# State-space stage: softplus remainder formed on TensorE, router's small steps on GpSimd

### Which function is being tuned?

```python
dt = softplus(einsum('blr,dr->bld', dt, dt_proj_w) + dt_proj_b)   # 256 channels, per position
dA = exp(dt[..., None] * A)                                       # 16 states per channel
dBu = (dt * u)[..., None] * Bm[:, :, None, :]
h = scan: h[l] = dA[l] * h[l-1] + dBu[l]
y = einsum('blds,bls->bld', h, Cm) + u * D
...
logits = -dist2(x, keys) + x @ rw.T + rb                          # 16 experts
topv, topi = top_k(logits, 4)
w = softmax(topv)
```

### What was edited?

The remainder is no longer formed on GpSimd. ScalarE forms w = e + 1; TensorE adds -w, 1 and ln w in one PSUM accumulation; VectorE takes the smaller of that and 0, adds e, and adds the relu. GpSimd keeps only the product dt u. Of the router, the subtraction of the largest logit, the mask (now a subtraction and a comparison), the masking and scaling of the weights, the count of the mask and the row indices go to GpSimd; VectorE writes the sorted slots straight into the row that is sent, and a DMA writes the row numbers that VectorE copied there. The row sent grows from 136 to 140 elements. The order changes on all four engines.

```diff
+            def softplus_rest(bb):
+                pe.wait_ge(sp_one, bb + 1)
+                nc.tensor.matmul(rest_ps, neg_ident, sp_w, start=True, stop=False)
+                nc.tensor.matmul(rest_ps, one_b[0:1, :], one_b[0:1, :].unsqueeze(1).to_broadcast([1, HALF * SEQ // P, P]),
+                                 start=False, stop=False)
+                pe.wait_ge(sp_ln, bb + 1)
+                nc.tensor.matmul(rest_ps, ident, sp_l, start=False, stop=True).then_inc(sp_sum, 1)
...
                 sum_states(b, j, 0, read)
-                sum_states(b, j, 1)
                 if has_next:
                     dt_proj(b + 1)
+                sum_states(b, j, 1)
+                sum_states(b, j, 2)
                 if has_prev:
                     transpose_x3(b - 1)
-                sum_states(b, j, 2)
+                if has_next:
+                    softplus_rest(b + 1)
                 sum_states(b, j, 3)
                 sum_states(b, j, 4)
-                if has_second:
-                    in_proj_u(b + 2, 0)
-                sum_states(b, j, 5)
                 if routes:
                     pe.wait_ge(yg_done, HALF * b + 1)
                     if j == 0:
                         find_logits(r)
                     else:
                         find_ranks(r)
+                if has_second:
+                    in_proj_u(b + 2, 0)
+                sum_states(b, j, 5)
                 if has_second:
...
+                act.wait_ge(sp_exp, bb + 1)
+                nc.scalar.activation(sp_w, sp_e, ACT.Copy, bias=1.0).then_inc(sp_one, 1)
             def softplus_ln(bb):
-                act.wait_ge(sp_back, bb + 1)
-                nc.scalar.activation(sp_w, sp_w, ACT.Ln).then_inc(sp_ln, 1)
+                act.wait_ge(sp_one, bb + 1)
+                nc.scalar.activation(sp_l, sp_w, ACT.Ln).then_inc(sp_ln, 1)
...
                 decays(b, j, 3)
-                if has_prev:
-                    store_x3t(b - 1, 1 - j, r if j == 0 else r + 1)
                 if has_next:
                     softplus_exp(b + 1, 1 - j)
                 decays(b, j, 4)
-                decays(b, j, 5)
                 if has_next:
                     softplus_ln(b + 1)
+                if has_prev:
+                    store_x3t(b - 1, 1 - j, r if j == 0 else r + 1)
+                decays(b, j, 5)
                 decays(b, j, 6)
                 decays(b, j, 7)
                 if has_next:
...
-            def cap_ln(bb):
-                dve.wait_ge(sp_ln, bb + 1)
-                nc.vector.tensor_tensor(sp_w, sp_w, sp_t, ALU.min).then_inc(sp_capped, 1)
+            def cap_rest(bb):
+                dve.wait_ge(sp_sum, bb + 1)
+                nc.vector.scalar_tensor_tensor(rest_ps, rest_ps, 0.0, sp_e, ALU.min, ALU.add).then_inc(sp_capped, 1)
+            def step_size(bb, j):
+                dve.wait_ge(sp_capped, bb + 1)
+                nc.vector.tensor_tensor(dt_s[j], rest_ps, dt_s[j], ALU.add).then_inc(dt_done, 1)
...
-            def below_largest(r):
+            def fill_top(r):
                 dve.wait_ge(route_step, ROUTE * r + 2)
-                nc.vector.tensor_tensor(weight, logits[:, :, 0:EXPERTS], top8[:, :, 0:1].to_broadcast([P, RT, EXPERTS]),
-                                        ALU.subtract).then_inc(route_step, 1)
                 nc.vector.memset(top8[:, :, TOP:], FOUND).then_inc(route_step, 1)
             def take_largest(r):
-                wait_apart(dve, route_step, ROUTE * r + 4)
+                wait_apart(dve, route_step, ROUTE * r + 3)
                 for i in range(RT):
                     last = nc.vector.match_replace(found[:, i, :], top8[:, i, :], logits[:, i, :], TAKEN)
                 last.then_inc(route_step, 1)
-            def find_mask(r):
+            def weight_sum(r):
+                dve.wait_ge(side_step, SIDE * r + 4)
+                nc.vector.tensor_reduce(w_sum, chosen, AX.X, ALU.add).then_inc(route_step, 1)
+            def invert_sum(r):
                 dve.wait_ge(route_step, ROUTE * r + 5)
-                nc.vector.tensor_tensor(mask, found[:, :, 0:EXPERTS], logits[:, :, 0:EXPERTS],
-                                        ALU.not_equal).then_inc(route_step, 1)
-            def masked_weight(r):
-                dve.wait_ge(route_step, ROUTE * r + 6)
-                dve.wait_ge(rexp_done, r + 1)
-                nc.vector.tensor_tensor(chosen, mask, weight, ALU.mult).then_inc(route_step, 1)
-            def weight_sum(r):
-                dve.wait_ge(route_step, ROUTE * r + 7)
-                nc.vector.tensor_reduce(w_sum, chosen, AX.X, ALU.add).then_inc(route_step, 1)
-            def invert_sum(r):
-                dve.wait_ge(route_step, ROUTE * r + 8)
                 nc.vector.reciprocal(w_sum, w_sum).then_inc(route_step, 1)
-            def store_weight(r):
-                dve.wait_ge(route_step, ROUTE * r + 9)
-                nc.vector.tensor_tensor(weight_all[:, bass.ds(RT * r, RT), :], chosen,
-                                        w_sum.unsqueeze(2).to_broadcast([P, RT, EXPERTS]), ALU.mult).then_inc(route_step, 1)
             def store_slots(r):
                 dve.wait_ge(rank_full, r + 1)
                 nc.vector.tensor_tensor(slot1, rank_ps, mask, ALU.mult).then_inc(route_step, 1)
+                nc.vector.tensor_tensor(slot1_all[:, bass.ds(RT * r, RT), :], rank_ps, mask, ALU.mult).then_inc(route_step, 1)
                 nc.vector.tensor_reduce(mask_new, mask.rearrange("p t e -> p e t"), AX.X, ALU.add).then_inc(route_step, 1)
             def sort_slots(r):
-                dve.wait_ge(route_step, ROUTE * r + 12)
-                nc.vector.tensor_tensor(mask_sum, mask_sum, mask_new, ALU.add).then_inc(route_step, 1)
-                nc.vector.tensor_copy(slot1_all[:, bass.ds(RT * r, RT), :], slot1).then_inc(route_step, 1)
-                for i in range(RT):
-                    last = nc.vector.max(slots[:, i, :], slot1[:, i, :])
-                last.then_inc(route_step, 1)
-            def fill_rows(r):
-                dve.wait_ge(route_step, ROUTE * r + 15)
+                wait_apart(dve, route_step, ROUTE * r + 9)
                 if not (isinstance(r, int) and r == 0):
                     wait_apart(dve, sent, PER_PAIR * r)
-                nc.vector.tensor_copy(pay[:, :, D:D + TOP], slots[:, :, 0:TOP]).then_inc(route_step, 1)
-                nc.vector.tensor_copy(pay[:, :, D + TOP:], rows_c[:, bass.ds(RT * r, RT), :]).then_inc(route_step, 1)
-                nc.vector.tensor_scalar(pay_i, slots[:, :, 0:TOP], -1.0, None, ALU.add).then_inc(route_step, 1)
+                for i in range(RT):
+                    last = nc.vector.max(pay[:, i, D:D + SLOTS], slot1[:, i, :])
+                last.then_inc(route_step, 1)
...
                 times_c(b, j, 0)
                 if has_prev:
                     residual(b - 1)
-                if odd:
-                    find_mask(r)
                 scan(b, j, 1)
                 times_c(b, j, 1)
+                if sends and j == 0:
+                    sort_slots(r - 1)
+                scan(b, j, 2)
                 if has_prev:
                     normalise(b - 1)
-                if sends and j == 0:
-                    fill_rows(r - 1)
-                scan(b, j, 2)
-                if odd:
-                    masked_weight(r)
                 times_c(b, j, 2)
+                scan(b, j, 3)
+                times_c(b, j, 3)
                 if odd:
                     weight_sum(r)
-                scan(b, j, 3)
+                scan(b, j, 4)
+                if has_next:
+                    cap_rest(b + 1)
+                gated(b, j, 0)
+                if has_next:
+                    step_size(b + 1, 1 - j)
+                times_c(b, j, 4)
                 if odd:
                     invert_sum(r)
-                times_c(b, j, 3)
-                scan(b, j, 4)
-                gated(b, j, 0)
-                if odd:
-                    store_weight(r)
-                times_c(b, j, 4)
-                if has_next:
-                    cap_ln(b + 1)
                 scan(b, j, 5)
                 times_c(b, j, 5)
-                scan(b, j, 6)
-                times_c(b, j, 6)
                 if even:
                     biased_logits(r)
-                if odd:
-                    store_slots(r)
-                scan(b, j, 7)
+                scan(b, j, 6)
                 if even:
                     largest(r)
                 if odd:
-                    sort_slots(r)
+                    store_slots(r)
+                times_c(b, j, 6)
+                if even:
+                    fill_top(r)
+                scan(b, j, 7)
                 times_c(b, j, 7)
-                if even:
-                    below_largest(r)
...
-            def log_rest(bb):
-                wait_apart(pool, sp_exp, bb + 1)
-                nc.gpsimd.tensor_scalar(sp_w, sp_e, 1.0, 1.0, ALU.mult, ALU.add).then_inc(sp_one, 1)
-                wait_apart(pool, sp_one, bb + 1)
```

(182 more changed lines are left out.)

2 lines of the change are left out of this document (removed).

### What did one profiled run look like?

The page is one execution under the profiler, slowest core; times in us unless marked ns, Lnnn a source line. Parts: engine busy times, 40 slices in busy tenths (PEclk is TensorE's granted clock), DMA queues, the critical chain, the costliest instruction groups (busy, mean ns, idle before and its releaser), DMA issues. The chain is left out here.

```text
span 3493.3 us, 63823 instructions
## 1 busy us (share of the span) xinstructions
PE 2881.6 (82%) x17851; PEld 2249.4 (64%) x17946; DVE 2445.8 (70%) x4773; ACT 1919.1 (55%) x4808; POOL 1784.8 (51%) x1502
## 2 busy tenths in 40 slices
PE   6899989889889999957777777777776389999975
PEld 4666666666678888846555555555554289999961
DVE  3666665666624334349999999999999667777767
ACT  3655565665644444447666666656665145555543
POOL 1111111111135435448899999898999534444431
PEclk9999898999999999979899999888998699999997
DMA  8222222332000000023333323333433422222235
GB/s 237 82 81 81 80 83 63 88 92 81 1 1 1 0 0 0 0 110 126 141 119 139 149 116 140 147 119 116 154 133 116 138 72 62 63 65 63 64 99 178
DMA packets 261188, 314.17 MB, mean 90 GB/s; under 512 B 23519, under 2 KB 230507, under 8 KB 252816
## 3 DMA queue, kind: packets, MB, share of 16 engines
q1 hardware_dynamic: 244240, 278.90, 24.1%
q0 software_dynamic: 16896, 34.64, 2.9%
HBM read 192.80 MB, written 113.31 MB: 88 GB/s over the span
## 5 line engine op out<-in xcount | busy, mean ns | idle before, releaser
L890 PE MATMUL ps<-arena,cst 128*128 128x256 f32 x2048 | 569.4, 427 | 238.0 <-DVE arena L1531 237.3
L890 PEld LDWEIGHTS ps<-arena,cst 128*128 128x128 f32 x2048 | 416.4, 211 | 373.9 <-DVE arena L1531 314.8
L2013 POOL TENSOR_TENSOR arena<-arena 128x1024 f32<-128x1024 f32 x256 | 598.5, 2360 | 25.7 <-DVE ps L1521 17.8
L1521 DVE TENSOR_TENSOR_SCAN ps<-ps,arena 128x1024 f32<-128x1024 f32 x256 | 585.5, 2287 | 24.4 <-POOL arena L2013 22.2
L1302 ACT ACTIVATE arena<-ps,arena 128x128 f32<-128x128 f32 x1088 | 311.6, 370 | 320.0 <-PE ps L1006 320.0
L2102 POOL DMA_INDIRECT results<-arena x272 | 272.4, 1001 | 317.0 <-DVE arena L1809 192.0
L1241 ACT ACTIVATE ps<-arena 128x255 f32<-128x255 f32 x1024 | 426.1, 462 | 0.8
L1909 POOL TENSOR_TENSOR qT<-arena 128x512 fp32r<-128x512 f32 x64 | 81.5, 1274 | 584.7 <-ACT arena L1071 584.7
L1077 ACT ACTIVATE arena<-ps,arena 128x128 f32<-128x128 f32 (+1 forms) x1024 | 347.2, 429 | 20.9 <-DVE arena L1357 20.9
L1006 PE MATMUL ps<-arena 128*128 128x128 f32 x2176 | 294.1, 278 | 40.4 <-DVE arena L1785 38.6
L1357 DVE TENSOR_REDUCE arena<-ps 128x4 f32<-128x512 f32 (+1 forms) x256 | 245.0, 957 | 114.8 <-PE ps L677 106.0
(11 more groups left out here) (211 smaller groups left out, 5471.1 us busy)
## 6 DMA issues: line engine op xcount, KB each, us to landing
arena<-bc_rows SPq DMA_DIRECT2D x64, 2048.0 KB, 7.9
gathered<-arena SPq DMA_DIRECT2D x130, 544.0 KB, 6.4
arena<-gathered SPq DMA_DIRECT2D x272, 68.0 KB
arena<-results SPq DMA_DIRECT2D x16, 1024.0 KB, 5.6
results<-arena POOLq DMA_INDIRECT x272
arena<-L_attn_x SPq DMA_DIRECT2D x32, 128.0 KB, 2.1
x_tok<-arena SPq DMA_DIRECT2D x32, 128.0 KB, 2.0
late<-x_tok SPq DMA_DIRECT2D x16, 256.0 KB, 2.7
```

The costliest lines, as they stand in the source:

```text
L890: last = nc.tensor.matmul(y_ps[h], ident, hc[q % RING_OUT][:, s, :], start=False, stop=quad == QUADS - 1 and s == SG - 1)
L1521: nc.vector.tensor_tensor_scan(dA_ps[q % 2].rearrange("p s l -> p (s l)"), dA_ps[q % 2].rearrange("p s l -> p (s l)"), dBu[q % RING_IN].re ...
L2013: nc.gpsimd.tensor_tensor(dBu[q % RING_IN], b_all[j][:, SG * quad:SG * (quad + 1), :], du_s[:, h, :].unsqueeze(1).to_broadcast([P, SG, SEQ ...
```

### How long did it take before?

| | |
|---|---|
| median of 3 runs | 3487.33 us (3486.54 to 3487.39) |
| profiled execution, its own time | 3495.14 us |
| its span in the trace | 3493.3 us |
| PE / VectorE / ScalarE / GpSimd busy | 82% / 70% / 55% / 51% |
| state-space stage | about 1520 to 2740 us of the span |
| VectorE there, 1900 to 2100 us | 188.5 of 200 us busy |

### What did the forecast say?

VectorE was taken to bound the state-space stage: about 6 us less per pair, in some 14 of 16 pairs 84 us, less 2 given back by the last routing: 3404 us, 8 in 10 between 3365 and 3445.

### Did it help?

Faster: a run takes 3.0% less time than it did.

The changed kernel takes 3386.91 us (median of 4 runs, 3367.26 to 3395.07), against 3486.93 us for the kernel before in the same comparison: a ratio of 0.9696, 95% interval 0.966 to 0.9731, 100 us less.

What follows compares the result with a forecast made beforehand.

Steps and rivals of the forecast that it cites:

- VectorE's time sets the pace: State-space stage: VectorE is the pacing engine, busy 188.5 of 200 us, about 71 of the 76 us per pair of batches.
- The small steps are long because GpSimd's multiplies hold them up: Router steps on VectorE: at most 64 elements, yet 1.97, 1.77 and 1.40 us, read as held up by GpSimd's long multiplies.
- 10.5 us taken off, 3 us added per pair: VectorE per pair: router steps 8.7 us and two caps go; cap and sum 2.8, second small product 0.2 come; net 7.5 less.
- GpSimd would nearly bind: GpSimd per pair: loses 10 us, gains about 2; needs some 61 us and 4 of issue gaps, next to VectorE's 64.
- 1.5 us more waiting per pair: State-space stage: allowance for added waiting, as TensorE waits for the logarithm ahead of the fourth sum, which VectorE's gating needs.
- The way to lose: TensorE's wait for the logarithm delays gating, then decays: 5 us in each of 32 batches, 160 against 105 saved, 3542 us.
- The last routing gives back 2 us: Last routing, after the final pair: more hops between engines give back 2 us of the saving.

### Why was the prediction right but for one step?

It forecast 3404 us, within 3365 to 3445 us (its terms add up to 3405); the kernel took 3386.91 instead of 3486.93. The sum was too cautious by 17 us. The times per pair of batches below are averages over thirteen whole pairs.

**VectorE's time sets the pace: right.** This is the main cause of the 100 us. In the state-space stage VectorE works 63.8 us per pair of batches instead of 70.7, with its waiting at 4.6 instead of 4.9 us, and the pair takes 68.4 us instead of 75.6. With five router steps put back on VectorE alone, the kernel took 3467.61 us, some 80 of the 100 us gone, although those steps handle at most 64 elements each.

**The small steps are long because GpSimd's multiplies hold them up: right.** The three dearest took 1.4 to 1.97 us on average for 16 or 64 elements. One of them, 1.77 us on average, took 0.16 us at the end of the stage, where no multiply ran beside it. In a test of this alone, 128 extra copies of 16 elements lasted 1.16 us each in the stage from SBUF and 0.175 us from PSUM, at the same places, and the kernels took 3484.05 and 3392.69 us. The assumption that goes with it, that a step is held for at most the rest of one GpSimd instruction, is wrong: with the subtraction of the largest logit back on VectorE, it lasted 5.1 us in seven of sixteen pairs, across two multiplies of 2.3, and halving the multiplies didn't shorten the copies. The prediction didn't rest on that, since it took the steps' lengths as the trace of before had them.

**10.5 us taken off, 3 us added per pair: right.** The steps taken off come to 10.2 us over the thirteen pairs. The cap and the sum measured 0.69 and 0.68 us, forecast at 0.7 each from a step of half the size, and the second small product (the ranks times the mask, written to a second place) 0.20, together 2.9. The net is 7.2 us, forecast at 7.5. VectorE's busy time fell by a little less, 6.9 us.

**GpSimd would nearly bind: right in kind.** It was forecast at 61 us of work per pair and measured at 59.8. How near the limit is, the run with the softplus remainder back on GpSimd shows: 3496.87 us, slower than the kernel before, with GpSimd working 70.6 of 76.9 us and VectorE waiting 13.0. So the two halves of the change are not additive. Moving the router's steps is worth the gain only since the softplus left GpSimd, and the softplus' move makes room but takes no work off VectorE (a cap and a sum of 2.7 us per pair for two caps of 1.8).

**1.5 us more waiting per pair: the step that failed.** "I allow 1.5 us more waiting per pair" was the term for TensorE's wait for the logarithm, on which VectorE's gating depends. VectorE's waiting fell by 0.3 us instead. New are waits of 0.7 us per pair for the remainder, 0.9 for GpSimd's reciprocal root of the normalisation and 0.3 for the decays, and the wait for the sums ahead of the gating is 1.7 instead of 1.5. Against that stand the waits for GpSimd's products (1.2 us per pair) and for the logarithm (0.6), which are gone, and 0.6 less waiting for TensorE's other results. The term was 1.8 us too high, 25 us in 14 pairs; the fall in busy time of 6.9 us instead of 7.5 took 9 us back. That leaves 16 to 17 us, which is the miss. With 7.2 us per pair instead of 6 and its 14 pairs, the saving in the stage would have come to 101 us; it measured 100.

**The way to lose: it didn't come.** It would have taken 5 us in each of 32 batches. The remainder was waited for 16 times in 23 batches, 0.6 us at the longest.

**The last routing gives back 2 us: right in size.** It gave back 1.3. From the last product with C to the first copy of the expert stage it is 73.5 us instead of 72.2. The last pair's steps now stand behind 16 sends in GpSimd's queue and are 22 us late, but the row they feed had to wait for those sends before, too, 17.2 us.

The new order of the steps was not tried on its own. It came along in the run with the five router steps back on VectorE, which is still 21 us faster than the kernel before. Apart from the order, VectorE sheds there some 1 us per pair (2.1 us of copies of slots and row numbers, against 1.1 us that the softplus and the second product add), 14 us in 14 pairs. By this account, which no run tested, some 7 us are left for the order and the softplus.

### What carries over to other kernels?

An instruction that is far longer than its size asks what another engine is doing at that moment: lay the two side by side in order of time, and see whether both end together. Where GpSimd streams through SBUF for most of a stage, small VectorE steps with all operands in SBUF can cost a microsecond or more each, and it pays to read one operand from PSUM (a product of 64 elements with one operand there took 0.20 us, inside a multiply in 14 of 15 cases), to use a form that isn't held up (the maximum of 8 and the reductions kept 0.25 us or less), or to hand them to GpSimd. The last is only worth it with room there: first take something off GpSimd, and count what it can't fill as work (here 6.1 us per pair when GpSimd set the pace, 3.6 of them gaps between its sends).

### What did the runs show of the hardware?

A held VectorE step can outlast one GpSimd instruction: 5.09 us across two multiplies of 2.3 us that ran back to back. It had begun 0.33 us ahead of the first of them, during one of GpSimd's sends, and starting ahead did not let it in. The Trainium skill, "SBUF — State Buffer", section "SBUF: two separate sides", has the lock held for the whole instruction of the one that starts first; read strictly, the longest hold here would be one multiply of this trace, 2.4 us, and the measurement shows twice that. With the multiplies cut into halves of 1.27 us, the mean of the held copies rose from 1.16 to 1.58 us.

The stages before the change, the same in all eight kernels, ended anywhere from 1528 to 1550 us, the earlier the higher TensorE's granted clock was there (0.97 to 0.95 over the first 1300 us, with TensorE busy 90% of them). This spread of 21 us is a fifth of the effect measured here, and a comparison of two single traces has to leave it out.
